# Embedding gathers that wait for the tile ahead of them, and an index turn that waits only for the identity matrix

**Profiler page.** The page is one execution under the profiler, slowest core; times in us unless marked ns, Lnnn a source line. Parts: engine busy times, 40 slices in busy tenths (PEclk is TensorE's granted clock), DMA queues, the critical chain, the costliest instruction groups (busy, mean ns, idle before and its releaser), DMA issues. The chain is left out here.

```text
span 1332.8 us, 23060 instructions
## 1 busy us (share of the span) xinstructions
PE 1105.8 (83%) x7468; PEld 961.7 (72%) x7468; DVE 832.9 (62%) x2531; ACT 675.4 (51%) x1702; POOL 799.1 (60%) x1252
## 2 busy tenths in 40 slices
PE   3679999999999999999999999999983238867661
PEld 3568888888888988898888889888882125655451
DVE  4356677777767867776786777676765874421110
ACT  0345656656565656666565666656653542421120
POOL 5366685767467657756865775454553005778774
PEclk9989999999999999999999999999996557898886
DMA  2010001100001001100100110000002002444442
GB/s 92 22 34 21 21 19 31 29 21 22 16 23 33 23 14 36 33 13 24 33 23 12 38 33 13 11 10 19 11 9 67 4 0 48 76 91 74 81 72 25
DMA packets 49082, 42.47 MB, mean 32 GB/s; under 512 B 6728, under 2 KB 44488, under 8 KB 48840
## 3 DMA queue, kind: packets, MB, share of 16 engines
q0 software_dynamic: 18432, 22.04, 8.7%
q1 hardware_dynamic: 30536, 19.00, 4.7%
HBM read 27.38 MB, written 13.63 MB: 31 GB/s over the span
## 5 line engine op out<-in xcount | busy, mean ns | idle before, releaser
L617 PE MATMUL mixed<-v,pT 128*128 128x132 f32 x2560 | 320.9, 277 | 1.3 <-DVE o L855 1.3
L617 PEld LDWEIGHTS mixed<-v,pT 128*128 128x128 f32 x2560 | 302.9, 190 | 2.9 <-issue 2.5
L849 DVE TENSOR_REDUCE neg_max<-scores 128x1 f32<-128x1024 f32 (+1 forms) x192 | 199.0, 1037 | 52.6 <-PE scores L418 52.1
L1077 POOL DMA_INDIRECT gram<-in_emb,ids x192 | 191.1, 995 | 67.3 <-issue 52.4
L1006 ACT ACTIVATE probs<-scores,neg_max 128x1024 f32<-128x1024 f32 (+1 forms) x192 | 186.5, 971 | 60.3 <-DVE neg_max L849 60.3
L1015 ACT ACTIVATE pT<-turned 128x512 f32<-128x512 f32 x211 | 125.4, 595 | 64.8 <-PE turned L598 64.4
L1119 POOL TENSOR_TENSOR zb<-row,gate 128x384 f32<-128x384 f32 x64 | 54.5, 852 | 152.4 <-DVE gate L887 152.0
L598 PE MATMUL turned<-con,probs 128*128 128x128 f32 x844 | 124.8, 276 | 19.6 <-ACT probs L1006 8.0
L416 PE MATMUL scores<-k_hi,q_hi 128*128 128x512 f32 x320 | 136.2, 426 | 2.3 <-DVE q_lo L752 2.3
L418 PE MATMUL scores<-k_hi,q_lo 128*128 128x512 f32 x320 | 126.5, 395 | 0.0
L417 PE MATMUL scores<-k_lo,q_hi 128*128 128x512 f32 x320 | 126.4, 395 | 0.0
(11 more groups left out here) (300 smaller groups left out, 2439.8 us busy)
## 6 DMA issues: line engine op xcount, KB each, us to landing
wd<-in_w_down SPq DMA_DIRECT2D x32, 171.0 KB
token_table<-w SPq DMA_DIRECT2D x16, 320.0 KB, 2.4
out_h<-h SPq DMA_DIRECT2D x16, 256.0 KB, 2.3
gram<-in_emb,ids POOLq DMA_INDIRECT x192, 2.6
wu<-in_w_up SPq DMA_DIRECT2D x8, 170.5 KB, 4.2
w<-in_weights SPq DMA_DIRECT2D x1, 1174.0 KB, 7.7
xg<-token_table,slots POOLq DMA_INDIRECT x64, 2.7
out_h<-yw,slots POOLq DMA_INDIRECT x64
```

Of the source, the lines that this page charges most:

```text
L617: last = pe.matmul(mixed[:, 0:VW], pT[:, n % 2, j * P:(j + 1) * P], vals, start=(j == 0), stop=(last_half and j == half * 4 + 3))
L849: dve.tensor_reduce(neg_max[:, n % 4:n % 4 + 1], scores[:, (n % 2) * S:(n % 2) * S + width], AX_X, ALU.max, negate=True).then_inc(maxed, 1)
L1077: pool.indirect_dma_start(gram[:, t % 4, g, :], None, emb[g], bass.IndirectOffsetOnAxis(ap=ids[:, s, t, g:g + 1], axis=0)).then_inc(gather ...
```

**Old kernel.**

| what | value |
|---|---|
| median of 3 runs | 1336.95 us (1332.17 to 1338.37) |
| the profiled execution, its own time | 1334.77 us |
| its span in the profile | 1332.8 us |
| TensorE busy | 1105.8 us, 83% |
| VectorE busy | 832.9 us, 62% |
| GpSimd busy | 799.1 us, 60% |
| ScalarE busy | 675.4 us, 51% |
| gathers of embeddings, L1077, 192 of them | 191.1 us busy on GpSimd, 995 ns each |
| idle time of GpSimd ahead of them | 67.3 us |

**Task.**

```python
def _ngram_hash_ids(byte_sequence, n):
    L = byte_sequence.shape[1] - n + 1
    h = jnp.zeros((byte_sequence.shape[0], L), dtype=jnp.int64)
    for j in range(n):
        h = (h * 64 + byte_sequence[:, j:j + L]) % HASH_VOCAB        # 25000
    return h

combined = jnp.concatenate([_ngram_embed(byte_sequence, t, n) for t, n in zip(tables, (2, 3, 4))], axis=-1)
h = jnp.einsum('bsk,dk->bsd', combined, proj_w) + proj_b
h = h + attention(layernorm(h))     # three branches (strided conv keys, dot, cosine), each layer-normed, gated sum
h = h + experts(layernorm(h))       # 32 experts, each takes its top 256 tokens; weighted results are added back
```

**Patch.** The load of the identity matrix gets a semaphore of its own, and TensorE's turn of the indices waits for that one instead of for all four setup loads (the others are waited for right after the turn). Ahead of the gathers of a tile, GpSimd waits until the three gathers of the tile before it have landed: for every tile of sequences 1 to 7, and for tiles 2, 4 and 6 of sequence 0.

```diff
+        con_in = sem("con_in")
         loaded = sem("loaded")
...
-            sp.dma_start(con[:], consts[:, 0:NEAR]).then_inc(loaded, 16)
+            sp.dma_start(con[:], consts[:, 0:NEAR]).then_inc(con_in, 16)
             sp.dma_start(row[:], rows).then_inc(loaded, 16)
             sp.dma_start(col[:], cols).then_inc(loaded, 16)
             sp.dma_start(w[:], weights).then_inc(loaded, 16)
...
             def setup():
-                pe.wait_ge(loaded, 64)
+                pe.wait_ge(con_in, 16)
                 pe.wait_ge(ids_ready, 1)
                 for g in range(3):
                     last = pe.transpose(turned[:, g * TT:(g + 1) * TT],
                                         hashed[:, g, (1 if g < 2 else 0):(1 if g < 2 else 0) + P], ident[0:TT, 0:TT])
                 last.then_inc(ids_turned, 1)
+                pe.wait_ge(loaded, 48)
                 pe.wait_ge(setup_g, 7)
...
-                dve.wait_ge(loaded, 64)
+                dve.wait_ge(loaded, 48)
...
-            act.wait_ge(loaded, 64)
+            act.wait_ge(loaded, 48)
...
                 elif s > 0:
                     pool.wait_ge(item_full, AT["gram", s - 1, t + 4] + 1)
+                if s > 0 or t in (2, 4, 6):
+                    tiles = s * NT + t
+                    pool.wait_ge(gathered[(tiles - 1) % 4], ((tiles - 1) // 4 + 1) * (3 * 16))
                 for g in range(3):
                     pool.indirect_dma_start(gram[:, t % 4, g, :], None, emb[g],
                                             bass.IndirectOffsetOnAxis(ap=ids[:, s, t, g:g + 1], axis=0)
                                             ).then_inc(gathered[t % 4], 16)
```

**Predicted.** TensorE was taken to bound the loop, with nothing saturated in the opening. Opening 1.9 us plus five steady sequences 2.5 us gave 4.4 us lost, rounded down to 4.0 us: 1341.0 us, range 1335.5 to 1348.0 us.

**After the run.** Change in run time: +2.1%.

The changed kernel takes 1364.47 us (median of 9 runs, 1358.35 to 1366.37) against 1335.9 us for the kernel before on the same chips: a ratio of 1.0212, 95% interval 1.0191 to 1.0232. The profiled execution took 1364.12 us with a span of 1362.3 us, 29.5 us over the span before.

The account below looks back on a forecast made before the run.

Parts of the forecast that it names:

- Loop bound by TensorE, busy 595 of 620 us.: In the loop, TensorE was taken to bound the kernel, being busy for 595 of 620 us.
- TensorE's buffers would take up part of a stop: Steady sequences: buffers absorb part of one exposed pause's 1.4 us, so only 0.5 us is charged in each of five.
- A pause costs 1.4 us, the landing of 2.6 us less the pitch of 1.25 us.: Between tiles on GpSimd: a paused gather follows after 2.6 us instead of 1.25 us, costing about 1.4 us.
- Opening: two pauses less 1.0 us gained, 1.9 us in all: Opening: pauses at tiles 4 and 6 count 2.8 us, less 1.0 us from earlier setup; tile 6 lands about 1.9 us later.
- In the loop most tiles are far ahead of their use.: In the loop, gathers of most tiles come well before use; only one exposed pause in each of five steady sequences was charged.
- Steady sequences: one pause exposed ahead of the sum of a tile, 0.5 us each in five of them.: Steady loop: VectorE's 2.62 us wait for a token tile's sum grows by 1.4 us; 0.5 us charged per sequence, 2.5 us total.

**Why the forecast of a small loss was wrong.**

**The cause of the outcome.** The change makes the kernel 28.6 us slower (1364.47 against 1335.9 us), because GpSimd works its list strictly in order, and behind the gathers stand small results for which VectorE and ScalarE, in order as well, stop. With four pauses alone, at tile 3 of sequences 4 to 7, the kernel lost 12 us; with the pauses of sequence 1 alone, 8.5 us. With the traces of the kernel before and after laid side by side at the same units of the loop, 4.1 us are lost in the opening, 8 us at the pauses of sequence 1 and 16 us in the four steady sequences where the gathers of sequences 4 to 7 are issued. With all 59 waits kept but each for gathers two tiles back, which have landed, the loss was 4 to 5 us (ratio 1.0031): what costs is the time to the landing, far more than the waits as instructions. With the identity semaphore alone the kernel took 1332.27 us, no slower than before. The Trainium skill states the rule of the queues in "PSUM — Partial Sum Buffer", section "Engine vs sequencer instructions": "ScalarE/VectorE/GpSimdE queues are strict FIFO." The traces agree. In the row below, of the changed kernel, VectorE has stood for 10.30 us waiting for a power that takes GpSimd 0.89 us and that came only behind the run of paused gathers. The chain of small steps that ends in this power began at 121.38 us; below VectorE's row stands where it began before the change.

```profile
123.29 0.17 DVE L875 TENSOR_TENSOR logit<-o,rstd 128x9 f32<-128x9 f32 x1 [10.30 <-POOL rstd L1118]
```

```profile
105.62 0.20 POOL L1105 TENSOR_TENSOR sum_sq<-exp_sum 128x3 f32<-128x3 f32 x1
```

**The forecast.** It was 1341 us, in a range up to 1348 us, with the likeliest outcome within 0.5%. The direction of its central time was right, the size was 4 us against 28.6 us. Step by step:

- *Loop bound by TensorE, busy 595 of 620 us.* Right, and the reason why the steps matter: such a loop makes up nothing of a stop that reaches TensorE. The forecast drew the opposite from it, that TensorE's buffers would take up part of a stop. They took up nothing: with a pause at tile 3 alone, ScalarE waited 1.9 us longer for the shift in two of the four places, and each time the kernel lost 1.9 us.
- *A pause costs 1.4 us, the landing of 2.6 us less the pitch of 1.25 us.* Too small. The next gather starts 3.18 us after the last one and not 2.6 us, so a pause costs 1.9 to 2.0 us: between the landing of the last gather (2.42 us after its start here) and the next start lie 0.76 us that the landing time does not contain.
- *Opening: two pauses less 1.0 us gained, 1.9 us in all* (2.8 less 1.0 is 1.8). The structure was right: two pauses show, the third replaces a stall (before, a gather of tile 2 that started inside a VectorE pass took 2.20 us; after, those of this tile take 0.94 us), and the gathers of tile 3 start 0.9 us earlier. The first gather of tile 6 starts at 40.97 us instead of 37.93 us, 3.0 us later, which is two pauses of 2.0 us less 0.9 us. Up to the first unit of the loop a further 1.1 us is added, which makes 4.1 us. Its cause is not shown, and it may be no part of the change: the kernel with the pauses of sequence 1 alone, whose opening is as before, is 1.0 us late there too.
- *In the loop most tiles are far ahead of their use.* True, and beside the point. It judged the gathers by who needs the gathered rows (TensorE, hardly waiting). It missed the run for sequence 1, seven tiles back to back, six of them with a pause, ahead of the first `rstd` of the loop: the chain of that power was begun at 121.38 us instead of 105.62 us, VectorE stood still for 10.3 us and TensorE for 6.0 us. This term of 8 us was missing from the sum altogether.
- *Steady sequences: one pause exposed ahead of the sum of a tile, 0.5 us each in five of them.* The right place in the list but the wrong item. The first result behind the paused gathers is not the sum but the shift and `rstd` of the second norm, and ScalarE already waited for it before the change:

```profile
409.03 0.49 ACT L1028 ACTIVATE w<-h,shift,rstd 128x128 f32<-128x128 f32 x1 [2.34 <-POOL shift L1144]
```

  After, this wait is 6.2 us once and 5.4 us three times, and TensorE then stands for 3.8 to 4.6 us until ScalarE releases it; before, it stood 0.8 us there. The cost was 16 us in four sequences instead of 2.5 us. The sum is indeed next in line: with the small power put ahead of the paused gathers, the four pauses cost 5 to 7 us instead of 12, and VectorE's wait for the sum rose from 2.6 us to between 4.2 and 5.4 us.

**What makes up a steady step.** With the whole change ScalarE's wait grew by 3.1 us in three of the four (5.4 less 2.3). About 2.0 us are the pause at tile 3, as the run with that pause alone shows (1.9 us where the gathers landed in their usual time). About 1.0 us is a gather that takes 1.93 us instead of 0.94 us, as it starts 0.1 us later against a pass of VectorE in every kernel with a wait at tile 2 of these sequences. The kernel with the waits moved two tiles back has this and no pause; ScalarE waits 1.1 us longer there, and the kernel loses 0.7 to 1.5 us for each of these sequences. The Trainium skill tells of such a hold in "SBUF — State Buffer", section "SBUF: two separate sides": VectorE and GpSimd share a pair of ports, and of a VectorE operation with two inputs in SBUF and a GpSimd operation that reads SBUF the one that starts first keeps the pair for its whole instruction, while the other is blocked. The trace agrees with a hold: the pass reads `qk_raw` and `inv_norm`, the gather reads `ids`, and the long gather ends 0.82 us after the pass. That it is the ports was not tested apart.

**The share of the clock.** It is a companion, not the cause. In the four steady stretches TensorE's busy time grew by 5.8 of 16.8 us, as it ran a few us at 1.2 GHz after each stop; in the stretch from unit 6 to unit 9, 2.4 of 8.4 us (busy 12.30 before, 14.71 us after). The larger part is idle time that ends with a named engine. With a pause at tile 3 alone two of the four steps cost 1.9 us each at a granted clock of 1.00, so the step does not need the lower clock.

**What stays open.** Why the last gather of tile 2 of sequence 4 took 3.2 us to land with the whole change and 4.3 us with the four pauses alone, and not 2.5 us, was not found; it makes the first of the four steps larger. Nor was it tested whether the long gather of 1.93 us costs the 1 us by itself, as no run moved it back. The third pause of the opening and those of sequences 2 and 3 were not run by themselves. For sequences 2 and 3 the traces laid side by side show no step, which agrees with their costing nothing.

**What to carry to other kernels.**

A wait put into an engine's list delays all that stands behind it, so price it by the next results of that list that another in-order engine waits for, and not by the user of what the wait guards. Rows in which someone already waits on that engine (here ScalarE, 2.34 us for the shift) name the places without slack, and a run of items back to back adds up its waits ahead of the next such result. If a pause is needed, issue the small urgent results ahead of it: here that gave back half of the loss.

**What the runs showed of the hardware.**

- From the start of a gather to the start of the next one, which waits for its landing, pass 3.2 us. The landing comes 2.4 to 2.6 us after the start in most cases, and the waiting gather starts 0.76 to 0.78 us after it, in 18 of the 19 places of the changed kernel where GpSimd stood for a landing.
- A gather issued inside a VectorE pass over 128x1024 float32 values took 1.93 us on GpSimd, ending 0.82 us after the pass; one begun 0.1 us earlier against the same pass took 0.94 us. The short one started 0.07 us before the first of VectorE's two passes ended, the long ones 0.02 us after it. A shift of a tenth of a us at one place made GpSimd 1 us later in each of four sequences.
- Every wait of TensorE of 3.6 to 6.0 us inside the loop was followed by a stretch at 1.2 GHz, which with the whole change added about half as much again to the idle time in the steady sequences (5.8 us on 11.0 us). Waits of 2.7 and 2.8 us, with a pause at tile 3 alone, were not; no rule is drawn from this, as the lower clock also came without a long wait. The same wait of 2.02 us near 333 us was followed by the lower clock in the kernel before and not with the four pauses alone, and the kernel before was 1.7 us slower at that place.
